# Last attention of a fused transformer kernel: turned scores in four pieces, weighted values by half of the heads, turned maxima copied by ScalarE

## The chip, the cores and the metric

One Trainium2 chip, one program on all 8 of its cores (two dies of four). Each core computes two of the 16 batch rows. The metric is device microseconds of the slowest core; the time of a kernel is the median of its runs.

## The reference

Four layers, each an attention over a shared context and a feed-forward part, are applied one after the other to `x` (16 x 56 tokens x 128). The change lies in the last attention:

```python
x = x + _L3_xattn_ref(_layernorm(x, axis=-1), ctx_1024, mask_BxS2_bk0, L3_xattn_W_Q, ...)

def _L3_xattn_ref(q_input, kv_input, key_padding_mask, W_Q, b_Q, W_K, b_K, W_V, b_V, W_O, b_O):
    D_MODEL = 128
    N_HEAD = 16
    D_H = D_MODEL // N_HEAD
    q = q_input @ W_Q + b_Q
    k = kv_input @ W_K + b_K
    v = kv_input @ W_V + b_V
    ...
    sim = jnp.einsum('bhqd,bhkd->bhqk', q, k) / jnp.sqrt(jnp.float32(D_H))
    mask = key_padding_mask[:, None, None, :]
    sim = jnp.where(mask, neg_inf, sim)
    attn = jax.nn.softmax(sim, axis=-1)
    out = jnp.einsum('bhqk,bhkd->bhqd', attn, v)
    out = out.transpose(0, 2, 1, 3).reshape(B, LQ, D_MODEL)
    return out @ W_O + b_O
```

For a core that is 2 batch rows x 16 heads of 8 features, 56 queries, 1500 keys.

## The kernel before

The stage is `attend_sets`. Its work is cut into eight groups, numbered n = 0 to 7: a batch row (`b`, two of them) times a set of four heads (`g = n % 4`). A group has 4 x 56 = 224 rows of scores (`SET_ROWS`), 1500 keys in 12 chunks of 125 (`CHUNKS`). Every engine runs a loop of ten steps (`GROUPS + LAG`), written out in full, and in step n three groups are in work:

- **Group n, the maxima.** TensorE's `rows(places)` computes scores with the queries on the partitions, six matmuls of 112 rows x 500 keys, each into a bank of PSUM (`PLACES`). VectorE's `tops` reduces each to its maximum (L2801), and then three small instructions put the negated maxima, in two parts, into `negs`.
- **Group n - 1, the exponentials.** TensorE's `maxima()` transposes `negs` into bank 6 (`OUT`); VectorE copies the three turned rows into partitions 96 to 98 of the queries `QB` (L2809), so that the next scores come out with the maximum already taken off. `turned(part)` computes the scores again, with the keys on the partitions, 12 matmuls of 125 x 224 in two parts of six, both into banks 3, 4 and 5; ScalarE's `powers(part)` takes the exponential of all three banks at once (L2704) into the buffer `P`. `turned` may write the banks when the exponential before it is done.
- **Group n - 2, the weighted values.** `values()` multiplies `P` with the values: for each of 12 chunks and each of four heads one matmul of 9 columns of weights (8 features and a one for the denominator) and 56 moving columns, the four heads into partitions 0, 32, 64 and 96 of bank 6 (L2613). ScalarE's `outputs()` copies the result (L2712).

TensorE's order in a step is: rows(0, 1), `maxima`, rows(2), the key projection (n = 0, 1, 2), the denominators' matmul (n = 7), the value projection (n = 2, 3, 5; into bank 5), rows(3), `turned(0)`, rows(4, 5), `values`, `turned(1)`. The value projection waits for the last exponential of the step before, since it writes bank 5; `turned(0)` waits in its fifth matmul until ScalarE's `values_out` (L2446) has emptied bank 5. ScalarE's order: `high_keys` (L2432), copies of denominators, `values_out`, `powers(0)`, `outputs`, `powers(1)`. VectorE's: the first maximum, the copy of the turned maxima, two maxima, `low_keys` (L2439, after `high_keys`), the other three. GpSimd lays out the queries of the second batch row. The sync engine moves keys. `keep_busy` (L115) is matmuls of the identity, without use but for the load.

Semaphores: `st_ps` counts parts of turned scores, `p_in` exponentials, `m_in` copied maxima, `o_ps` and `o_in` weighted values and their copies, `top_in` maxima, `v_ps` and `vh_in` the value projection and its copy, `t_ps` turned maxima, `negs_in` maxima ready to be turned. `maxima` waits for `o_in` too: the copied maxima and the weighted values share bank 6.

Of the kernel before, what the change touches and what calls it, by code (L numbers as in the profile page):

```python
# [41 lines left out]
SETS = 4  # L42
SET_ROWS = HEADS // SETS * TOK
VCOLS = 9
PART = CHUNKS // 2
SLOTS = 4
QUAD = 32
HIDDEN = -2.0 ** 126
# [30 lines left out]
def live(n, lag, total):  # L79
    return lag <= n < total + lag  # L80
# [139 lines left out]
class Kernel(Stack):  # L220
# [2229 lines left out]
    def attend_sets(self, s3):  # L2450
# [4 lines left out]
        READY, LAST = (SETS - 1) * TOK, SETS - 1  # L2455
        HROWS = SET_ROWS // 2
        PLACES = (0, 2, 7, 0, 2, 7)
        OUT = 6
        SIDE = 1
        self.stage = "l3att"  # L2460
        with ExitStack() as ctx:
# [69 lines left out]
            def _(pe):  # L2531
# [11 lines left out]
                def one(n, u):  # L2543
# [6 lines left out]
                    def rows(places):  # L2550
                        s = u // SETS
                        for p in places:
                            half, i = p // BANKS, p % BANKS
                            if p == 0:
                                pe.wait_ge(ks_in[s][g], n // UNROLL * 48 + 48)
                                if g == 0:
                                    pe.wait_ge(mask_in[s], n // UNROLL * 16 + 16)
                                if n == 0:
                                    pe.wait_ge(row_in, 32)
                                pe.wait_ge(qb_in, n + 1)  # L2560
                                if n != 0:
                                    pe.wait_ge(top_in, 6 * n - 2)
                            elif n > 0 or p >= 3:
                                pe.wait_ge(top_in, 6 * n + p - 2)
                            elif p == 2:
                                pe.wait_ge(blank, 1)
                            pe.matmul(PS[0:HROWS, PLACES[p], 0:BANK_KEYS],  # L2567
                                      QB[s][0:97, g, HROWS * half:HROWS * half + HROWS],
                                      KS[s][0:97, g, BANK_KEYS * i:BANK_KEYS * i + BANK_KEYS],
                                      start=True, stop=True).then_inc(sr_ps, 1)  # L2570

                    def turned(part):
                        s, a = (u - 1) % UNROLL // SETS, (u - 1) % SETS
                        if n == 1 and part == 0:
                            pe.wait_ge(ones_in, 32)
                        if part == 0:
                            pe.wait_ge(m_in, n)
                        if n - 1 + part > 0:
                            pe.wait_ge(p_in, 2 * n - 2 + part)
                        for k in range(PART):  # L2580
                            if k == 4 and part == 0:
                                if late:
                                    pe.wait_ge(vh_in, b * BANKS + BANKS)
                                if g >= 2 and more:
                                    pe.wait_ge(vh_in, b * BANKS + BANKS + g - 1)
                            at = CHUNK * (PART * part + k)
                            mm = pe.matmul(PS[0:CHUNK, 3 + k // 2, SET_ROWS * (k % 2):SET_ROWS * (k % 2) + SET_ROWS],
                                           KS[s][:, a, at:at + CHUNK], QB[s][:, a, :], start=True, stop=True)
                        mm.then_inc(st_ps, 1)

# [10 lines left out]
                        mm.then_inc(t_ps, 1)  # L2601


                    def values():
                        s, a = (u - 2) % UNROLL // SETS, (u - 2) % SETS
                        pe.wait_ge(m_in, min(n, GROUPS))
                        if n >= 4:
                            pe.wait_ge(o_in, n - 3)
                        pe.wait_ge(vh_in, (n - 2) // SETS * BANKS + BANKS)
                        pe.wait_ge(p_in, 2 * n - 2)  # L2610
                        for k in range(CHUNKS):
                            for h in range(SETS):
                                mm = pe.matmul(PS[QUAD * h:QUAD * h + VCOLS, OUT, 0:TOK],  # L2613
                                               VS[s][:, k, a, h, :], P[u % 2][:, k, TOK * h:TOK * h + TOK],
                                               start=k == 0, stop=k == CHUNKS - 1)
                        mm.then_inc(o_ps, 1)

                    now, then, before = live(n, 0, GROUPS), live(n, 1, GROUPS), live(n, 2, GROUPS)
                    if n == 1:
# [15 lines left out]
                    if weighs:  # L2635
                        pe.wait_ge(o_in, n - 3)
                        pe.matmul(PS[:, SIDE, 0:SET_ROWS], picked, OC[:, 0, :, :], start=True, stop=True
                                  ).then_inc(den_ps, 1)
                    if late or g >= 2 and more:
                        if n >= 2:  # L2640
                            pe.wait_ge(p_in, 2 * n - 2)
                        if late:
                            self.project_values(pe, s3, u // SETS, 2, 5)
                        else:
                            self.project_values(pe, s3, 1 - u // SETS, g - 2, 5)
                    if n == 0:
                        self.keep_busy(pe, 3, 1)
                    if now:
# [2 lines left out]
                        self.keep_busy(pe, 3, 2)  # L2651
                    if then:
                        turned(0)
                    if now:
                        rows((4, 5))
                    if n == GROUPS + 1:
                        pe.wait_ge(o_in, GROUPS - 1)
                        pe.wait_ge(den_in, 1)
# [2 lines left out]
                    if n == GROUPS + 1:  # L2661
                        self.keep_busy(pe, PLACES[0], 4)
                    if before:
                        values()
                    if then:
                        turned(1)

                picked = SEL[:, :, :].rearrange("p h c -> p (h c)")
                for n in range(GROUPS + LAG):
# [17 lines left out]
            @block.scalar  # L2687
            def _(act):
                act.wait_ge(xt_ps, 1)
                act.copy(XT[:, :], PS[:, 6, 0:128]).then_inc(xt_in, 1)  # L2690
                for i in range(SETS):
                    act.wait_ge(t2_in, i + 1)
                    act.copy(queries(i), wide(t2[i][:, :])).then_inc(qh_in, 1)

                def one(n, u):
                    b = n // SETS
                    s = (u - 1) % 2


                    def powers(part):  # L2700
                        act.wait_ge(st_ps, 2 * n - 1 + part)
                        if part == 0 and n >= 3:
                            act.wait_ge(o_ps, n - 2)
                        act.activation(  # L2704
                            P[s][:, PART * part:PART * part + PART, :].rearrange("p (i j) r -> p i (j r)", j=2),
                            PS[0:CHUNK, 3:6, 0:2 * SET_ROWS], ACT.Exp).then_inc(p_in, 1)


                    def outputs():
                        a = (u - 2) % SETS  # L2710
                        act.wait_ge(o_ps, n - 1)
                        act.copy(OC[:, bass.ds((n - 2) // SETS, 1), a, :], PS[:, OUT, 0:TOK].unsqueeze(1)  # L2712
                                 ).then_inc(o_in, 1)

                    g, more = u % SETS, n < GROUPS - SETS
                    if g < BANKS and more:
                        self.high_keys(act, s3, 1 - u // SETS, g, SIDE)
                    if n == 2 * SETS - 1:
                        act.wait_ge(den_ps, 1)
                        act.copy(den[:, :, :].rearrange("p g q -> p (g q)"), PS[:, SIDE, 0:SET_ROWS]  # L2720
                                 ).then_inc(den_in, 1)
                    if n == GROUPS + 1:
                        act.wait_ge(den_ps, 2)
                        act.wait_ge(inv_in, 2)
                        act.copy(den[:, 0:LAST, :].rearrange("p g q -> p (g q)"), PS[:, SIDE, 0:READY]).then_inc(den_in, 1)
                    if g >= 2 and more:
                        self.values_out(act, s3, 1 - u // SETS, g - 2, 5)
                    if g == 1 and SETS < n < GROUPS:
                        self.values_out(act, s3, u // SETS, 2, 5)
                    if live(n, 1, GROUPS):  # L2730
                        powers(0)
                    if live(n, 2, GROUPS):
                        outputs()
                    if live(n, 1, GROUPS):
                        powers(1)

                run_steps(GROUPS, LAG, UNROLL, one)
                act.wait_ge(zt_ps, 1)
                act.activation(ZT[:, :, 0:TOK], PS[:, 4, 0:OWN_TOK].rearrange("p (b q) -> p b q", q=TOK),
                               ACT.Identity, bias=cout[:, 0:1]).then_inc(zt_in, 1)  # L2740
# [39 lines left out]
            def _(v):  # L2780
# [11 lines left out]
                def one(n, u):  # L2792
# [10 lines left out]

                    if now:
                        tops((0,))
                    if live(n, 1, GROUPS):
                        a = (u - 1) % UNROLL
                        v.wait_ge(t_ps, n)
                        v.tensor_copy(QB[a // SETS][96:99, a % SETS, :],  # L2809
                                      PS[0:3, OUT, 256:256 + SET_ROWS]).then_inc(m_in, 1)  # L2810
                    if now:
                        tops((1, 2))
                    if g < BANKS and n < GROUPS - SETS:
# [114 lines left out]
```

## Time and profile before

| | us |
|---|---|
| median of 3 runs | 510.96 |
| runs | 506.91 to 511.22 |
| the profiled execution | 509.1 |
| its span on the slowest core | 507.4 |
| busy in it: TensorE, VectorE, ScalarE | 456.5, 359.6, 259.9 |
| the stage's ten steps in it | 421.5 to 474.8 |

The span runs from the first to the last instruction of the slowest core; 1.7 us of the execution's time lie around it. All eight cores lie between 504.2 and 507.4 us. Times in the rows are from the span's start. In a row of the timeline PE is a matmul, PEld its load of weights, DVE is VectorE, ACT ScalarE; a matmul in full float32 leaves two records.

### The profile page before, as it was taken

What the parts mean: (1) busy time and instruction counts of PE and PEld (TensorE: products, weight loads), DVE (VectorE), ACT (ScalarE), POOL (GpSimd) and SP (SyncE); (2) the same over time, 40 slices, a digit from 0 to 9 for tenths busy, and PEclk for the clock granted to TensorE, in tenths of its full rate; (3) what the DMA queues carried; (4) which work ended last, traced back from release to release, by engine and by line L of the source; (5) the groups of instructions that cost most, each with busy time, mean ns of one, the idle gap of its engine ahead of it and who ended that gap; (6) DMA issues with size and microseconds to landing.
All of it is one profiled execution on the core that took longest, in us unless ns stands there. A gap on an engine that the chain in (4) does not pass through costs nothing. (4 is left out here: it accounts for less than half of the span.)

```text
span 507.4 us, 10104 instructions; the slowest of 8 cores (504.2 to 507.4 us)
## 1 busy us (share of the span) xinstructions
PE 456.5 (90%) x3913; PEld 388.3 (77%) x3913; DVE 359.6 (71%) x892; ACT 259.9 (51%) x489; POOL 91.8 (18%) x125
## 2 busy tenths in 40 slices
PE   5989999999998789998889988899999869999894
PEld 4788879999786366787775977799999567777784
DVE  4369699996585678844688865888885737878345
ACT  2238778884413345553266933666554333555252
POOL 4034335510002000000021122351100414000110
PEclk9997999999998989999989999999999899999998
DMA  4132389999460579996100022490000381620000
GB/s 104 17 87 85 114 235 238 248 273 201 103 119 3 174 220 246 201 195 158 35 0 3 1 62 76 109 313 2 1 1 1 97 165 33 132 55 3 3 2 5
DMA packets 59886, 52.22 MB, mean 103 GB/s; under 512 B 9636, under 2 KB 53294, under 8 KB 59838
## 3 DMA queue, kind: packets, MB, share of 16 engines
q1 hardware_dynamic: 59306, 51.32, 41.6%
q8 instruction: 31, 0.51, 0.4%
q10 hardware_dynamic: 532, 0.26, 0.2%
q14 instruction: 17, 0.14, 0.1%
HBM read 46.72 MB, written 0.09 MB: 92 GB/s over the span
## 5 line engine op out<-in xcount | busy, mean ns | idle before, releaser
L115 PE MATMUL PS<-all_ident 128*128 128x128 f32 x626 | 81.9, 283 | 10.2 <-PEq L230 6.0
L115 PEld LDWEIGHTS PS<-all_ident 128*128 128x128 f32 x626 | 76.6, 197 | 12.3 <-issue 11.3
L868 DVE TENSOR_TENSOR l0f_hl<-l_P,l0f_hh 128x448 fp32r<-128x448 f32 x64 | 46.2, 769 | 6.6 <-ACT l0f_hh L811 6.0
L803 ACT ACTIVATE l_P<-PS,l_P 128x448 f32<-128x448 f32 x64 | 40.3, 640 | 13.5 <-PE PS L737 13.5
L1990 ACT CAST l2att_PT<-PS 125x512 fp32r<-125x512 f32 x42 | 21.9, 595 | 29.7 <-PE PS L1922 29.7
L2801 DVE TENSOR_REDUCE l3att_parts<-PS 112x1 f32<-112x500 f32 x48 | 30.2, 671 | 6.3 <-PE PS L2567 5.9
L811 ACT CAST l0f_hh<-l_P 128x448 fp32r<-128x448 f32 x64 | 34.6, 570 | 0.0
L2030 DVE TENSOR_REDUCE l2att_neg<-PS 128x1 f32<-128x1500 f32 x14 | 24.1, 1719 | 10.2 <-PE PS L1915 10.2
L1178 ACT ACTIVATE l_P<-l_P,l1c_small 128x500 f32<-128x500 f32 x24 | 16.8, 701 | 25.4 <-DVE l1c_small L1228 25.4
L2036 DVE TENSOR_TENSOR l2att_PT<-PS,l2att_PT 125x512 fp32r<-125x512 f32 x42 | 26.3, 681 | 2.4 <-ACT l2att_PT L1990 2.4
L735 PE MATMUL PS<-l_cTs 128*128 128x448 f32 x64 | 24.7, 385 | 0.6 <-ACT l_P L803 0.6
L752 PE MATMUL PS<-l0f_hh,l_cTs 128*128 128x448 f32 x64 | 24.1, 376 | 0.8 <-DVE l0f_hl L868 0.8
L736 PE MATMUL PS<-l_cTs 128*128 128x448 f32 x64 | 24.3, 380 | 0.0
L737 PE MATMUL PS<-l_cTs 128*128 128x448 f32 x64 | 24.3, 380 | 0.0
L831 POOL CAST l_cTs<-l0f_w 128x512 fp32r<-128x512 f32 x16 | 12.4, 774 | 63.6 <-PE PS L754 33.3
L754 PE MATMUL PS<-l0f_hh,l_cTs 128*128 128x448 f32 x64 | 23.5, 368 | 0.0
L753 PE MATMUL PS<-l0f_hl,l_cTs 128*128 128x448 f32 x64 | 23.5, 368 | 0.0
L1999 ACT ACTIVATE l_P<-PS,l2att_neg 128x1500 f32<-128x1500 f32 x14 | 21.5, 1538 | 3.3 <-DVE l2att_neg L2030 3.3
L833 POOL TENSOR_TENSOR l_cTs<-l0f_w,l_cTs 128x512 fp32r<-128x512 f32 x16 | 22.7, 1418 | 1.3
L1922 PEld LDWEIGHTS PS<-all_ident,l_P 128*125 128x125 f32 x168 | 20.2, 188 | 3.0 <-DVE l_P L2044 2.2
L1922 PE MATMUL PS<-all_ident,l_P 128*125 128x128 f32 x168 | 20.9, 274 | 1.2 <-DVE l_P L2044 1.2
L1959 PE MATMUL PS<-l2att_PT,l_cc 125*128 125x256 f32 x72 | 21.3, 296 | 0.2 <-issue 0.2
(589 smaller groups left out, 1150.2 us busy)
## 6 DMA issues: line engine op xcount, KB each, us to landing
all_stock<-in_ctxT SPq DMA_DIRECT2D x12, 750.0 KB, 8.2
l0f_w<-in_L_ffn_W SPq DMA_DIRECT2D x16, 256.0 KB, 4.1
all_stock<-in_L_ffn_w SPq DMA_DIRECT2D x16, 256.0 KB
l_spare<-in_ctx SPq DMA_DIRECT2D x6, 672.0 KB
l0f_GB<-l0f_gates SPq DMA_DIRECT2D x8, 448.0 KB, 7.0
l_cT<-in_ctxT SPq DMA_DIRECT2D x4, 750.0 KB, 7.9
l_W<-in_ctx SPq DMA_DIRECT2D x4, 672.0 KB
l_QC<-in_ctxT SPq DMA_DIRECT2D x2, 750.0 KB, 10.1
```

The costliest lines, as they stand in the source:

```text
L115: pe.matmul(self.PS[:, bank, 0:128], self.ident[:, :], self.ident[:, :], start=True, stop=True)
L735: pe.matmul(h, w1h[s][:, cols], tokens(XTh, half), start=True, stop=False)
L736: pe.matmul(h, w1h[s][:, cols], tokens(XTl, half), start=False, stop=False)
L737: pe.matmul(h, w1l[s][:, cols], tokens(XTh, half), start=False, stop=True).then_inc(h_ps, 1)
L752: pe.matmul(y, w2h[s][:, cols], hh[:, half, c, :], start=(c == 0), stop=False)
L803: act.activation(hf[i % RING], PS[:, c, 0:HALF_TOK], ACT.Gelu, bias=b1[:, e, c:c + 1]).then_inc(h_in, 1)
L811: act.copy(hh[:, half, c, :], hf[i % RING]).then_inc(hh_in, 1)
L868: v.tensor_tensor(hl[:, half, c, :], hf[i % RING], hh[:, half, c, :], ALU.subtract).then_inc(hl_in, 1)
L1922: mm = pe.transpose(PS[0:CHUNK, 3 * s1 + g, 128 * j:128 * j + 128], P[s1][:, at:at + CHUNK], ident[:, :])
L2030: v.tensor_reduce(neg[:, s:s + 1], E, XY_AXES, ALU.max, negate=True).then_inc(top_in, 1)
L2036: v.tensor_tensor(PT[:, 4 * g:4 * g + 4, at, 1, :], PS[0:CHUNK, 3 * s1 + g, :].rearrange("k (c r) -> k c r", r=128), PT[:, 4 * g:4 * g + 4 ...
L2801: v.tensor_reduce(parts[:, u % 2, half, i:i + 1], PS[0:HROWS, PLACES[p], 0:BANK_KEYS], X_AXIS, ALU.max, negate=True).then_inc(top_in, 1)
```

## The change

The exponentials of a group come in four pieces instead of two (`PIECES`: first chunk, number of chunks, first bank): four chunks in banks 3 and 4, two chunks in bank 5, and both again. `turned` and `powers` follow it. `values` is called twice, for heads 0 and 1 and for heads 2 and 3. The order in TensorE's step becomes: rows(0, 1), `maxima`, rows(2), key projection, denominators, rows(3), `turned(0)`, value projection, rows(4), `turned(1)`, rows(5), `turned(2)`, values of two heads, `turned(3)`, values of the other two. ScalarE copies the turned maxima, first thing in its step, `values_out` comes behind the first exponential, and `outputs` behind the last. VectorE loses its copy.

```diff
+        PIECES = ((0, 4, 3), (4, 2, 5), (6, 4, 3), (10, 2, 5))
@@ turned(part)
+                        first, count, bank = PIECES[part]
                         if part == 0:
                             pe.wait_ge(m_in, n)
-                        if n - 1 + part > 0:
-                            pe.wait_ge(p_in, 2 * n - 2 + part)
-                        for k in range(PART):
-                            if k == 4 and part == 0:
-                                if late:
-                                    pe.wait_ge(vh_in, b * BANKS + BANKS)
-                                if g >= 2 and more:
-                                    pe.wait_ge(vh_in, b * BANKS + BANKS + g - 1)
-                            at = CHUNK * (PART * part + k)
-                            mm = pe.matmul(PS[0:CHUNK, 3 + k // 2, SET_ROWS * (k % 2):SET_ROWS * (k % 2) + SET_ROWS],
+                        if n > 1 or part >= 2:
+                            pe.wait_ge(p_in, 4 * (n - 1) + part - 1)
+                        if part == 1:
+                            if late:
+                                pe.wait_ge(vh_in, b * BANKS + BANKS)
+                            if g >= 2 and more:
+                                pe.wait_ge(vh_in, b * BANKS + BANKS + g - 1)
+                        for k in range(count):
+                            at = CHUNK * (first + k)
+                            mm = pe.matmul(PS[0:CHUNK, bank + k // 2, SET_ROWS * (k % 2):SET_ROWS * (k % 2) + SET_ROWS],
                                            KS[s][:, a, at:at + CHUNK], QB[s][:, a, :], start=True, stop=True)
                         mm.then_inc(st_ps, 1)
@@ values
-                    def values():
+                    def values(heads):
-                        pe.wait_ge(m_in, min(n, GROUPS))
-                        if n >= 4:
-                            pe.wait_ge(o_in, n - 3)
-                        pe.wait_ge(vh_in, (n - 2) // SETS * BANKS + BANKS)
-                        pe.wait_ge(p_in, 2 * n - 2)
+                        if heads[0] == 0:
+                            pe.wait_ge(m_in, min(n, GROUPS))
+                            if n >= 4:
+                                pe.wait_ge(o_in, n - 3)
+                            pe.wait_ge(vh_in, (n - 2) // SETS * BANKS + BANKS)
+                            pe.wait_ge(p_in, 4 * (n - 1))
                         for k in range(CHUNKS):
-                            for h in range(SETS):
+                            for h in heads:
...
-                        mm.then_inc(o_ps, 1)
+                        if heads[-1] == SETS - 1:
+                            mm.then_inc(o_ps, 1)
@@ TensorE's step, behind the denominators
-                    if late or g >= 2 and more:
-                        if n >= 2:
-                            pe.wait_ge(p_in, 2 * n - 2)
-                        (project_values)
...
                     if then:
                         turned(0)
+                    if late or g >= 2 and more:
+                        pe.wait_ge(p_in, 4 * (n - 1))
+                        (project_values)
                     if now:
-                        rows((4, 5))
+                        rows((4,))
+                    if then:
+                        turned(1)
+                    if now:
+                        rows((5,))
+                    if then:
+                        turned(2)
...
                     if before:
-                        values()
+                        values((0, 1))
                     if then:
-                        turned(1)
+                        turned(3)
+                    if before:
+                        values((2, 3))
@@ ScalarE
                     def powers(part):
-                        act.wait_ge(st_ps, 2 * n - 1 + part)
+                        first, count, bank = PIECES[part]
+                        act.wait_ge(st_ps, 4 * n - 3 + part)
                         if part == 0 and n >= 3:
                             act.wait_ge(o_ps, n - 2)
                         act.activation(
-                            P[s][:, PART * part:PART * part + PART, :].rearrange("p (i j) r -> p i (j r)", j=2),
-                            PS[0:CHUNK, 3:6, 0:2 * SET_ROWS], ACT.Exp).then_inc(p_in, 1)
+                            P[s][:, first:first + count, :].rearrange("p (i j) r -> p i (j r)", j=2),
+                            PS[0:CHUNK, bank:bank + count // 2, 0:2 * SET_ROWS], ACT.Exp).then_inc(p_in, 1)
+                    def turned_maxima():
+                        a = (u - 1) % UNROLL
+                        act.wait_ge(t_ps, n)
+                        act.copy(QB[a // SETS][96:99, a % SETS, :], PS[0:3, OUT, 256:256 + SET_ROWS]
+                                 ).then_inc(m_in, 1)
@@ ScalarE's step
+                    if live(n, 1, GROUPS):
+                        turned_maxima()
                     (high_keys, copies of denominators)
+                    if live(n, 1, GROUPS):
+                        powers(0)
                     (values_out)
                     if live(n, 1, GROUPS):
-                        powers(0)
+                        powers(1)
+                        powers(2)
+                        powers(3)
                     if live(n, 2, GROUPS):
                         outputs()
-                    if live(n, 1, GROUPS):
-                        powers(1)
@@ VectorE's step, between the first and the second maximum
-                    if live(n, 1, GROUPS):
-                        a = (u - 1) % UNROLL
-                        v.wait_ge(t_ps, n)
-                        v.tensor_copy(QB[a // SETS][96:99, a % SETS, :],
-                                      PS[0:3, OUT, 256:256 + SET_ROWS]).then_inc(m_in, 1)
```

A name in brackets stands for code that is only moved.

## Rows read from the trace of the kernel before

**Rows 1.** Busy time by stretches, each one step: n = 3 and n = 6
```profile
core 4: us, PE busy (x) PEld busy (x) DVE busy (x) ACT busy (x) POOL busy (x), PEclk, DMA share, GB/s
...
438.29:444.56 6.27, 5.74 (x127) 4.55 (x126) 4.65 (x10) 3.37 (x4) 0.00 (x0) 1.00 1.02 212
...
456.15:461.48 5.33, 5.09 (x118) 3.66 (x117) 4.47 (x10) 2.79 (x3) 0.00 (x0) 1.00 0.01 3
```

**Rows 2.** Timeline of step n = 6: start, length, engine, line, operation, tiles, shape, count
```profile
456.15 0.28 PEld L2567 LDWEIGHTS PS<-l_cTs 97*112 97x112 f32 x2
...
456.68 0.68 DVE L2801 TENSOR_REDUCE l3att_parts<-PS 112x1 f32<-112x500 f32 x1 [0.87 <-PE PS L2567]
456.70 0.36 PE L2599 MATMUL PS<-all_ident,l3att_negs 112*3 112x112 f32 x2
...
457.39 0.38 DVE L2809 CAST l_cTs<-PS 3x224 fp32r<-3x224 f32 x1
457.41 0.17 PEld L2567 LDWEIGHTS PS<-l_cTs 97*112 97x112 f32 x1 [0.44 <-DVE l3att_parts L2801]
...
457.86 0.73 PEld L2587 LDWEIGHTS PS<-l_cTs 99*125 99x125 f32 x6 [0.28 <-DVE l_cTs L2809]
...
458.81 1.29 ACT L2704 ACTIVATE l3att_P<-PS 125x1344 f32<-125x1344 f32 x1 [1.07 <-PE PS L2587]
459.12 0.17 PEld L2567 LDWEIGHTS PS<-l_cTs 97*112 97x112 f32 x1 [0.41 <-DVE l3att_parts L2801]
...
459.54 1.37 PE L2613 MATMUL PS<-l_QC,l3att_VS 125*9 125x56 f32 x96
460.83 0.73 PEld L2587 LDWEIGHTS PS<-l_cTs 99*125 99x125 f32 x6
...
461.48 0.29 PEld L2567 LDWEIGHTS PS<-l_cTs 97*112 97x112 f32 x2
```

**Rows 3.** Layer one's matmuls into two halves in turn; eight into one place
```profile
227.70 0.27 PE L1097 MATMUL PS<-l_QC,l1c_PT 125*64 125x128 f32 x1
227.71 0.27 PE L1097 MATMUL PS<-l_c,l1c_PT 125*64 125x128 f32 x1
227.81 0.27 PE L1097 MATMUL PS<-l_QC,l1c_PT 125*64 125x128 f32 x1
...
L765 PE MATMUL PS<-all_ident,l_P x8: 273/273/273, 45.8 to 46.6; 128*8 128x128 f32 x8
```

**Rows 4.** Timeline of step n = 3: the value projection and its copy
```profile
439.93 0.95 PEld L2422 LDWEIGHTS PS<-l3att_wv,l_cT 128*125 128x125 f32 x8 [0.82 <-ACT l3att_P L2704]
...
441.11 0.59 ACT L2446 COPY l3att_VS<-PS 125x512 f32<-125x512 f32 x1 [1.23 <-PE PS L2422]
```

**Rows 5.** Timeline of the end of step 1 and of step n = 2
```profile
429.50 0.74 DVE L2439 SCALAR_TENSOR_TENSOR l3att_kl<-PS,l3att_bk,l3att_kh 128x500 fp32r<-128x500 f32 x1
...
432.50 0.35 PE L2599 MATMUL PS<-all_ident,l3att_negs 112*3 112x112 f32 x2
...
433.76 1.03 PE L2422 MATMUL PS<-l3att_wv,l_cT 128*125 128x128 f32 x8
...
433.96 0.68 ACT L2432 ACTIVATE l3att_kh<-PS,l3att_bk 128x500 fp32r<-128x500 f32 x1 [0.70 <-PE PS L2415]
```

**Rows 6.** Timeline of steps 6 and 7: two short copies of ScalarE
```profile
460.98 0.21 ACT L2712 COPY l3att_OC<-PS 128x56 f32<-128x56 f32 x1 [0.87 <-PE PS L2613]
...
463.05 0.34 ACT L2720 COPY l3att_den<-PS 128x224 f32<-128x224 f32 x1
```

**Rows 7.** Timeline of steps 8 and 9
```profile
467.44 0.12 PEld L2599 LDWEIGHTS PS<-all_ident,l3att_negs 112*3 112x3 f32 x2 [0.54 <-issue]
...
468.68 0.74 PEld L2587 LDWEIGHTS PS<-l_cTs 99*125 99x125 f32 x6
...
471.63 0.30 PEld L2659 LDWEIGHTS PS<-l3att_OC,l3att_SEL 128*128 128x128 f32 x2
...
473.33 0.74 PEld L2613 LDWEIGHTS PS<-l3att_P,l3att_VS 125*9 125x9 f32 x56 [0.45 <-issue]
```

## What the change is predicted to do

> **What bounds the kernel now.** I read three views, in this order. The busy time in stretches cut at each step of `attend_sets` [rows 1] shows that only this stage is touched and what a step costs: a plain step (n = 6; n = 4 and 7 are the same to 0.01 us) takes 5.33 us, one that also projects values 6.27 (n = 3; n = 5 takes 6.26). The stage is no engine's sum: in the plain step PE shows work for 5.09 us, DVE 4.47, ScalarE 2.79. The granted clock is 1.00, the level of 2.4 GHz, in every step, so no term below is about the clock. The timeline of one plain step [rows 2] then shows what sets its 5.33 us. The reader is to follow one chain, 0 being the first score matmul at 456.15: the first maximum runs on DVE from 0.53 to 1.21; DVE's cast of the turned maxima follows, 1.24 to 1.62; `turned(0)` starts on PE at 1.71; `rows(4, 5)` end the wait for DVE at 2.97; `values` starts at 3.39, `turned(1)` at 4.68, the next step's `rows` at 5.33. From 2.97 on PE is never without work. So whatever is added to PE behind 2.97 lengthens the step by its full length.
>
> Third, the timeline of a matmul of layer one that writes two halves of the partitions in turn [rows 3], for the price of the part that I think decides.
>
> **Weighted values by half of the heads.** The four heads write to partitions 0, 32, 64, 96. Before, they take turns: 12 chunks x 4 heads x 2 records = 96 records of 56 columns between 459.54 and 460.83, 1.29 us [rows 2]. What do two heads in turn cost? With one group of columns a 128-column record follows the last after some 0.11 us (eight records from 45.8 to 46.6); with two groups in turn, two such records start together and the next pair 0.11 us later [rows 3]. So a group takes one record per 0.11 us, and groups run side by side. Scaled to 56 columns that is 0.048 us. If the 96 records went two at a time they would need 48 x 0.048 = 2.3 us; four at a time it is 24 x 0.048 = 1.16. The measured 1.29 says four at a time, with 0.13 for entry and exit. `values((0, 1))` issues 24 records to each of two groups: still 24 turns, so 1.29 us for half of the work. With `turned(3)`, which uses the whole width, between the halves, they can't run beside each other. **Each `values` becomes 2.58 us, +1.29 on PE, eight times.** Bounds: nothing (a half costs half, 0.65) and 1.16 or 1.37 (the row's full length with its drain) per half.
>
> The Trainium skill has a rule that would give the other end: "TensorE: Matmul & The Clock Gate", section "Back-to-back issue gap", has matmuls of 1 to 64 columns follow each other at a floor of about 25 ns, however few columns they have. With 48 matmuls in 1.29 us the mean here is 27 ns, so the whole loop could be at that floor, and a half would then cost 24 x 27 ns = 0.65 us. The pairs of the layer-one rows speak against it, as they go by group.
>
> **Turned scores and exponentials in four pieces.** The twelve matmuls stay: six take 0.65 us (460.83 to 461.48), 0.108 each [rows 2]. The exponentials go from 2 x 1344 to 2 x (896 + 448) elements a partition. From 0.34 us for a copy of 224 and 1.29 for 1344 [rows 2, 6] a line gives 0.85 ns an element and 0.15 fixed: 0.91 and 0.53, together 2.88 against 2.58. Bounds by the nearest rows: 0.59 (512 elements, [rows 4]) to 1.29 for the 896. ScalarE's sum, with the new copy (0.34, the 224-element row; it was 0.38 on DVE) and the outputs (0.21), is 3.4 us, or 4.0 with `values_out`: hidden under PE's step. What is not hidden is the first piece, since `turned(2)` writes the banks that it reads.
>
> **Turned maxima on ScalarE.** The transposes end at 457.06 [rows 2], so ScalarE copies from 0.95 to 1.29. Then `turned(0)` no longer waits for it, but for `rows(3)`, queued ahead of it, which waits for the first maximum (1.26, [rows 2]) and takes 0.39 (0.17 of weights, then 500 columns). So the removed cast gains 1.71 - 1.65 = 0.06 us here. DVE is relieved of 0.38 us a step, for which nobody waits any more. The copy stands behind the previous step's last exponential and outputs on ScalarE, and the transposes wait for these outputs: they end some 0.35 us into the step, when the transposes start anyway. Where the halves were cheap, this cover would be gone and it would cost 0.1.
>
> **A plain step after** (n = 4, 6, 7): `turned(0)` 1.65 to 2.08; exponential, by the row's distance of 0.95 from weights to Exp [rows 2] less two matmuls, 2.38 to 3.29; meanwhile rows(4), `turned(1)` and rows(5) end at 2.8, and PE waits; `turned(2)` 3.34 to 3.77; half to 5.06; `turned(3)` to 5.28; half to 6.57. Against 5.33: **+1.24, times three, 3.7**.
>
> **A step that projects values** (n = 3, 5). The projection moves from ahead of rows(3) behind `turned(0)`, which ends its wait for the last exponential (0.8 us of PE's wait before 439.93, [rows 4]). But `values_out` is now queued behind the first exponential, and `turned(1)` and all after it wait for that. Projection, eight records of 128 columns at 0.11 [rows 3], 2.08 to 2.95; `values_out` could start 1.18 after its begin [rows 4], at 3.26, and does at 3.30, to 3.89; `turned(1)` 3.94 to 4.16; rows(5) to 4.40; `turned(2)` to 4.83; half 6.12; `turned(3)` 6.34; half 7.63. Against 6.27: **+1.36, twice, 2.7**. The wait gained is given back at `values_out`.
>
> **n = 2.** Step 1 gains nothing: its maxima end behind `low_keys` (429.50), which waits for ScalarE's `high_keys`, and so the transposes of step 2 stay at 432.50 [rows 5]. rows(3) now starts where the projection did (433.76), `turned(0)` ends at 434.40, `high_keys` at 434.64 [rows 5], first exponential 434.70 to 435.61, `values_out` to 436.21, then as above 436.48, 436.72, 437.15, 438.44, 438.66, 439.95. The next step began at 438.29 [rows 1]: **+1.7**.
>
> **n = 8 and 9.** In times of before: the transposes start 0.2 earlier than 467.44 [rows 7], as DVE is early now; the busy matmuls keep `turned(0)` 1.24 behind, at 468.48 to 468.91; exponential to 470.10; `turned(2)` 470.58; half 471.87; `turned(3)` 472.09; half 473.38; outputs (0.15 behind, 0.21 long, [rows 6]) 473.74. For these waits the denominators' matmul, 471.63 before, now at 473.78; busy matmuls 1.25; the last `values`, nothing between its halves, 475.03 to 477.61. Before: 473.33 + 1.29 = 474.62 [rows 7]. **+3.0**. What follows hangs on its outputs.
>
> **Sum**: 3.7 + 2.7 + 1.7 + 3.0 = 11.1 us. The profiled execution took 509.1 us (span 507.4 and 1.7 around it): 520.2. The median of the runs, 510.96, would give 522. I say 521.
>
> **The rivals.**
> - *A half costs half*: the matmuls go by a floor each. Sixteen halves at 0.65 take 10.3 us off the sum: +0.8, so some 510. For it: 1.29 us over 48 matmuls is 27 ns, which could be such a floor. Against: in [rows 3] two groups side by side keep the pitch that one group has, so it is the group that sets it. It decides if a half stays under 0.92 us (0.8 + 16 x 0.27 = 5.1). The Trainium skill's floor of the section named above is this rival's rule. Chance 0.10; not slower.
> - *The halves cost 1.29, but half of it is absorbed*, since PE waits 0.55 us before `turned(2)` in the plain step and would find work there: 8 x 0.65 = +5, so 514. Against: PE's queue is in order, and `values` stands behind `turned(2)`. Chance 0.06.
> - *Cadence falls to DVE's*: 4.47 - 0.38 = 4.1 us of work in a plain step, with halves at 0.65 and the first exponential done before rows(5): 0.8 in three steps, 0.6 in three: -4, so 505. It needs `turned(0)` 0.5 us earlier than the first maximum allows. Chance 0.02.
> - *Dear pieces*: an 896-element exponential near 1.29 and 0.1 us at each of 16 changes between whole width and groups: 8 x 0.38 + 1.6 = +4.6 more, 526. Chance 0.08.
>
> **How the numbers follow.** The forecast has 0.74, and by itself 517 to 524: 16 x 0.13 less where a half takes 1.16, and 506.9 to 511.2 as the runs' base. From 515 to 527 the range leaves out the three rivals below and little of the rest. About 1% (5.1 us) is what a measurement of this kernel can tell from no change; beyond 516.1 lie the forecast and the dear pieces: slower 0.82; within it the first two rivals: 0.16; faster 0.02.
>
> **What would show it.** In the changed kernel's profile: 48 records of a half between some 1.2 and 1.3 us, pairs 0.049 apart (0.65 us: I am wrong, and the time is near 510); a plain step of 6.6; exponentials of 0.9 and 0.5; ScalarE idle; `turned(2)` waiting for the first exponential; `turned(1)` waiting for `values_out` at n = 2, 3, 5; the stage's end some 11 us later and nothing different behind it. A plain step below 5.9 with halves of 1.2 would mean that my chain is wrong.

## The result and the profile after

The changed kernel takes 522.43 us (median of runs from 520.13 to 523.79) against 510.57 of the kernel before (four runs, 506.91 to 511.22): the ratio is 1.0234, 95% interval 1.0198 to 1.027, 11.9 us slower. The forecast was 521 in a range of 515 to 527. A few runs of a kernel come out up to 8 per cent slower than its others; the result has none of them, and every median and ratio below leaves them out.

The page of the profile, span and busy time:

```profile
span 521.5 us, 10123 instructions; the slowest of 8 cores (517.3 to 521.5 us)
...
PE 465.0 (89%) x3913; PEld 396.5 (76%) x3913; DVE 356.7 (68%) x884; ACT 264.7 (51%) x513; POOL 91.2 (17%) x125
```

PE shows 8.5 us more than the 456.5 of before. The number of its instructions is the same, 3913: the same matmuls keep it busy longer. VectorE has the eight copies less, ScalarE these and 16 exponentials more. The span is 14.1 us longer than the 507.4 of before; 1.7 of it lie ahead of the stage, in code that did not change, so the medians' 11.9 is the number to keep.

Busy time in stretches (columns as in [rows 1]). The first begins at the transposes of step n = 2; then come the steps 3 to 7, step 7 up to the transposes of step 8; the last stretch goes from there to the start of the last copy of outputs:

```profile
434.23:442.00 7.77, 7.23 (x125) 5.89 (x125) 4.69 (x10) 4.47 (x7) 0.56 (x1) 1.00 0.59 118
442.00:449.83 7.83, 7.15 (x128) 5.85 (x124) 4.18 (x9) 4.02 (x7) 0.00 (x0) 1.00 0.84 181
449.83:456.60 6.77, 6.38 (x120) 5.05 (x116) 3.99 (x9) 3.36 (x6) 0.00 (x0) 1.00 0.01 2
456.60:464.43 7.83, 7.15 (x128) 5.85 (x125) 4.18 (x9) 4.01 (x7) 0.00 (x0) 1.00 0.01 2
464.43:471.22 6.79, 6.38 (x120) 5.05 (x116) 3.99 (x9) 3.35 (x6) 0.00 (x0) 1.00 0.01 2
471.22:478.37 7.15, 6.57 (x122) 5.36 (x118) 5.45 (x11) 3.91 (x8) 0.71 (x2) 1.00 0.01 2
478.37:489.05 10.68, 9.54 (x226) 8.56 (x226) 1.20 (x1) 3.65 (x7) 0.54 (x1) 1.00 0.01 2
```

A plain step went from 5.33 us to 6.79, the step with a value projection from 6.27 to 7.83 [rows 1]. The granted clock is 1.00 here too. VectorE works 3.99 us in a plain step of 6.79: it waits for PE.

The timeline of step n = 6, the same step as in [rows 2] (L2588 is `turned`, L2615 `values`, L2715 the exponential, L2823 the maxima, L2600 the transposes):

```profile
464.43 0.27 PEld L2567 LDWEIGHTS PS<-l_cTs 97*112 97x112 f32 x2
...
464.95 3.61 DVE L2823 TENSOR_REDUCE l3att_parts<-PS 112x1 f32<-112x500 f32 x6 [2.69 <-PE PS L2567]
464.98 0.35 PE L2600 MATMUL PS<-all_ident,l3att_negs 112*3 112x112 f32 x2
...
465.69 0.17 PEld L2567 LDWEIGHTS PS<-l_cTs 97*112 97x112 f32 x1 [0.43 <-DVE l3att_parts L2823]
465.78 0.64 PEld L2588 LDWEIGHTS PS<-l_cTs 99*125 99x125 f32 x4
...
466.65 1.35 ACT L2715 ACTIVATE l3att_P<-PS 125x896 f32<-125x896 f32 x2 [0.95 <-PE PS L2588]
...
467.62 0.51 PEld L2588 LDWEIGHTS PS<-l_cTs 99*125 99x125 f32 x4 [0.59 <-ACT l3att_P L2715]
...
468.25 1.19 PEld L2615 LDWEIGHTS PS<-l_QC,l3att_VS 125*9 125x9 f32 x48
...
468.35 0.92 ACT L2715 ACTIVATE l3att_P<-PS 125x896 f32<-125x896 f32 x1 [0.35 <-PE PS L2588]
...
469.53 0.29 PEld L2588 LDWEIGHTS PS<-l_cTs 99*125 99x125 f32 x2
...
469.94 1.19 PEld L2615 LDWEIGHTS PS<-l_QC,l3att_VS 125*9 125x9 f32 x48
...
470.05 0.54 ACT L2715 ACTIVATE l3att_P<-PS 125x448 f32<-125x448 f32 x1 [0.77 <-PE PS L2588]
...
471.22 0.27 PEld L2567 LDWEIGHTS PS<-l_cTs 97*112 97x112 f32 x2
```

Each half, 48 records instead of 96, runs from 468.25 to 469.53 and from 469.94 to 471.22: 1.28 us, as long as all four heads before (459.54 to 460.83, [rows 2]). `turned(2)` waits 0.59 us for the first exponential. `turned(3)`, two matmuls, holds PE from 469.53 to 469.94.

In step n = 3, where the projected values are copied (L2445) behind the first exponential:

```profile
444.20 0.92 ACT L2715 ACTIVATE l_QC<-PS 125x896 f32<-125x896 f32 x1 [0.94 <-PE PS L2588]
...
445.09 0.59 ACT L2445 COPY l3att_VS<-PS 125x512 f32<-125x512 f32 x1
...
445.78 0.29 PEld L2588 LDWEIGHTS PS<-l3att_QB,l3att_KS 99*125 99x125 f32 x2 [0.83 <-ACT l_QC L2715]
```

PE's 0.83 us is put down to the exponential, but that was over at 445.12; `turned(1)` waited for the copy, which ended at 445.68.

And at the end, steps 8 and 9 (compare [rows 7]):

```profile
478.37 0.09 PEld L2600 LDWEIGHTS PS<-all_ident,l3att_negs 112*3 112x3 f32 x2 [0.47 <-ACT l3att_OC L2730]
...
486.64 2.19 PEld L2615 LDWEIGHTS PS<-l3att_P,l3att_VS 125*9 125x9 f32 x96
...
489.05 0.21 ACT L2730 COPY l3att_OC<-PS 128x56 f32<-128x56 f32 x1 [2.89 <-PE PS L2615]
```

The last `values`, with nothing between its halves, takes 2.4 us to its copy, where 473.33 to 474.79 were 1.46 before.

### The profile page after: what moved, and what is told of

Read it like the earlier page. It is cut to its first block and busy times, and to the rows that moved or that the text cites. A ratio compares the mean times of both kernels' runs of the same rounds, so it can differ in the third digit from the quotient of the medians.

```text
span 521.5 us, 10123 instructions; the slowest of 8 cores (517.3 to 521.5 us)
## 1 busy us (share of the span) xinstructions
PE 465.0 (89%) x3913; PEld 396.5 (76%) x3913; DVE 356.7 (68%) x884; ACT 264.7 (51%) x513; POOL 91.2 (17%) x125
## 5 line engine op out<-in xcount | busy, mean ns | idle before, releaser
L114 PE MATMUL PS<-all_ident 128*128 128x128 f32 x626 | 83.8, 287 | 10.6 <-PEq L229 6.4
L114 PEld LDWEIGHTS PS<-all_ident 128*128 128x128 f32 x626 | 78.5, 201 | 12.8 <-issue 11.9
L2823 DVE TENSOR_REDUCE l3att_parts<-PS 112x1 f32<-112x500 f32 x48 | 29.6, 670 | 16.2 <-PE PS L2567 16.2
L734 PE MATMUL PS<-l_cTs 128*128 128x448 f32 x64 | 23.6, 369 | 0.9 <-ACT l_P L802 0.8
L830 POOL CAST l_cTs<-l0f_w 128x512 fp32r<-128x512 f32 x16 | 11.9, 741 | 65.3 <-PE PS L753 33.3
L735 PE MATMUL PS<-l_cTs 128*128 128x448 f32 x64 | 23.2, 363 | 0.0
L736 PE MATMUL PS<-l_cTs 128*128 128x448 f32 x64 | 23.2, 363 | 0.0
```

The source lines that it names most:

```text
L114: pe.matmul(self.PS[:, bank, 0:128], self.ident[:, :], self.ident[:, :], start=True, stop=True)
L734: pe.matmul(h, w1h[s][:, cols], tokens(XTh, half), start=True, stop=False)
L2823: v.tensor_reduce(parts[:, u % 2, half, i:i + 1], PS[0:HROWS, PLACES[p], 0:BANK_KEYS], X_AXIS, ALU.max, negate=True).then_inc(top_in, 1)
```

## Experiments

A time in us swings by a few tenths of a per cent from run to run; the stage's own length hardly does. So beside the ratio each row here has the time from the stage's first score matmul to the start of the last copy of outputs, on the slowest core of its profile (less what its first step, which does the same work in all, took beyond 4.06 us). Ratios are to runs of the kernel before that were taken with the experiment; their median is 509.80 us for 1 to 4 and 510.01 for 5 to 8.

| | time, us | ratio, 95% interval | stage, us | to before |
|---|---|---|---|---|
| before | 510.57 | | 53.3 | |
| the change | 522.43 | 1.0234 (1.0198 to 1.027) | 65.8 | +12.5 |
| 1 whole values in the change | 513.47 | 1.0074 (1.0049 to 1.01) | 57.4 | +4.2 |
| 2 halves alone | 517.52 | 1.0148 (1.0104 to 1.0192) | 60.9 | +7.6 |
| 3 halves by chunks in the change | 513.53 | 1.0087 (1.0057 to 1.0116) | 56.8 | +3.5 |
| 4 ScalarE's copy alone | 510.03 | 1.0003 (0.9979 to 1.0027) | 53.2 | -0.1 |
| 5 one head at a time | 534.68 | one run | 76.6 | +23.4 |
| 6 outputs early | 510.6 | 1.0022 (0.9987 to 1.0057) | 54.2 | +1.0 |
| 7 values in the gap | 511.30 | 1.0029 (0.9995 to 1.0062) | 53.7 | +0.4 |
| 8 gap and free bank | 507.07 | 0.9943 (0.9916 to 0.9969) | 50.6 | -2.7 |

The theory: a run over two heads costs as much as one over four, since each group of columns (one for each head) takes one record after the other at a pace of its own, whatever the other groups do. The rivals: each matmul takes a fixed least time; the pieces and their waits cost; cutting the run costs, however it is cut.

**1. Whole values in the changed kernel.**

```diff
-                        values((0, 1))
+                        values((0, 1, 2, 3))
                     if then:
                         turned(3)
-                    if before:
-                        values((2, 3))
```

> The changed kernel with one part undone: the weighted values of all four heads in one run, ahead of turned(3); the four pieces, the order of the rest and ScalarE's copy stay. Theory (a half of the heads costs as much as all four): the second run of 1.28 us goes from each of eight steps, and with it one change from groups to full width (0.1): 8 x 1.38 = 11.0 us off 522.4, about 511.5; a run of 96 records takes 1.3 us, a plain step 5.4. Rival (the pieces and their waits are what costs): the time stays above 518.

513.47 us. 8.4 of the stage's 12.5 us go with the halves, less than the 11.0 expected: a plain step takes 5.62, not 5.4. The profile shows what is left in the next plain step, whose first score matmul began at 457.61:

```profile
457.81 0.54 ACT L2713 ACTIVATE l_QC<-PS 125x448 f32<-125x448 f32 x1 [0.80 <-PE PS L2588]
...
458.25 0.20 ACT L2728 COPY l3att_OC<-PS 128x56 f32<-128x56 f32 x1
458.50 0.09 PEld L2600 LDWEIGHTS PS<-all_ident,l3att_negs 112*3 112x3 f32 x2 [0.71 <-ACT l3att_OC L2728]
```

The transposes wait for the outputs' copy, which stands behind the fourth exponential. In the change itself the second half of the values covers this. So a wait appears that the halves had hidden, and experiment 6 takes it away.

**2. The halves alone**, in the kernel before, nothing between them.

```diff
+                        for heads in ((0, 1), (2, 3)):
-                        for k in range(CHUNKS):
-                            for h in range(SETS):
+                            for k in range(CHUNKS):
+                                for h in heads:
...
```

> The kernel before with one part done alone: the weighted values first of heads 0 and 1, then of heads 2 and 3, with nothing between. Theory: 48 pairs at 0.049 us instead of 24 rounds of four: each run takes 2.36 to 2.41 us (as in step 9 of the changed kernel) instead of 1.29, on PE's path in eight steps: +8 x 1.05 = +8.4, about 519. Rival (matmuls go at a floor each, and halving costs only because turned(3) stands between): no change, 510 to 511.

517.52 us, +7.6 in the stage, where 8.4 were expected. PE in one step:

```profile
455.60 2.35 PE L2614 MATMUL PS<-l3att_P,l3att_VS 125*9 125x56 f32 x96
457.89 0.92 PE L2587 MATMUL PS<-l_cTs 99*125 99x224 f32 x6
```

2.29 us from the first record to the next matmul instead of 1.29, with the same 96 records. A least time for each matmul can't do this: the matmuls are the same, and only the order of the heads is changed.

**3. Halves by chunks in the changed kernel**: the same cut, the same `turned(3)` in it, but four heads in turn.

```diff
-                        for k in range(CHUNKS):
-                            for h in heads:
+                        for k in chunks:
+                            for h in range(SETS):
...
-                        values((0, 1))
+                        values(range(0, CHUNKS // 2))
                     if then:
                         turned(3)
                     if before:
-                        values((2, 3))
+                        values(range(CHUNKS // 2, CHUNKS))
```

> The changed kernel with its values cut otherwise: the first half is chunks 0 to 5 of all four heads, the second chunks 6 to 11, with turned(3) between as in the change. Theory (what counts is how many groups of columns are in turn): 12 rounds of four per half, 0.6 to 0.65 us, so as fast as with whole values but for one more change of width of 0.1 to 0.2 us a step: 512 to 513. Rival (cutting the run in two and putting full-width matmuls between is what costs): as the changed kernel, above 519.

513.53 us; the stage is 9.0 us shorter than in the change. Weights of the two halves, `turned(3)` between, and the next step:

```profile
461.33 0.61 PEld L2615 LDWEIGHTS PS<-l_QC,l3att_VS 125*9 125x9 f32 x48
...
462.04 0.29 PEld L2588 LDWEIGHTS PS<-l_cTs 99*125 99x125 f32 x2
...
462.44 0.61 PEld L2615 LDWEIGHTS PS<-l_QC,l3att_VS 125*9 125x9 f32 x48
...
463.15 0.27 PEld L2567 LDWEIGHTS PS<-l_cTs 97*112 97x112 f32 x2
```

0.71 us for a half with its way out, against 1.28. The cut is in the same place and the same two matmuls stand in it; it is the two idle groups that cost.

**4. ScalarE's copy alone**, in the kernel before, first in ScalarE's step.

```diff
+                    if live(n, 1, GROUPS):
+                        a = (u - 1) % UNROLL
+                        act.wait_ge(t_ps, n)
+                        act.copy(QB[a // SETS][96:99, a % SETS, :], PS[0:3, OUT, 256:256 + SET_ROWS]
+                                 ).then_inc(m_in, 1)
...
```

VectorE's copy goes.

> The kernel before with one part done alone: the turned maxima copied by ScalarE, first thing in its step. Theory: ScalarE is still at the second exponential of the step before, which ends 1.59 us into the step, so the copy ends at 1.95 instead of 1.62: turned(0) 0.3 us later in steps 4, 6 and 7 and nothing in those that wait for the exponential anyway: +1, about 511.5. Rival (VectorE's 0.38 us a step are on the path): -0.38 x 6 = -2.3, about 508.

510.03 us, no change. The time alone would also allow the 1 us more that was expected, but the stage is 0.1 us shorter, so both readings miss. In a plain step that began at 457.16:

```profile
457.47 1.29 ACT L2704 ACTIVATE l_QC<-PS 125x1344 f32<-125x1344 f32 x1 [0.61 <-PE PS L2587]
...
458.78 0.33 ACT L2719 CAST l_cTs<-PS 3x224 fp32r<-3x224 f32 x1
459.17 0.73 PEld L2587 LDWEIGHTS PS<-l_cTs 99*125 99x125 f32 x6 [0.56 <-ACT l_cTs L2719]
```

The copy did come behind the exponential, and `turned(0)` at 2.01 us instead of 1.71, as expected. But the step took 5.26, not 5.6: without the cast VectorE's other maxima end 0.38 earlier, and `rows(4, 5)`, which waited for them before, follow `turned(0)` at once. The late start and the wait that it replaces cancel.

**5. One head at a time**, in the kernel before.

```diff
+                        for heads in ((0,), (1,), (2,), (3,)):
...
```

The loops below it are those of experiment 2.

> The kernel before with the weighted values one head at a time, four runs of 24 records with nothing between. Theory (a group of columns takes one record of 56 columns per 0.049 us, and only groups in turn run side by side): 96 x 0.049 = 4.7 us per values instead of 1.29, records 0.049 apart; eight times +3.4 = +27, about 537. Rival (a floor per matmul with little to do with groups): 1.3 to 2.4 us, at most 520.

534.68 us, one run; +23.4 in the stage, where 27 were expected. In one step:

```profile
465.38 4.16 PEld L2614 LDWEIGHTS PS<-l3att_P,l3att_VS 125*9 125x9 f32 x96 [0.37 <-issue]
...
469.64 0.73 PEld L2587 LDWEIGHTS PS<-l_cTs 99*125 99x125 f32 x6
```

Four, two and one group in turn: 1.29, 2.29, 4.26 us for the same 96 records. The fewer groups in turn, the longer, nearly in proportion. 4.26 is below 96 x 0.049 = 4.70, as consecutive heads overlap for a moment where one ends and the other begins.

In all these runs a group also adds into one place, so no run parts the group from the place. The value projection speaks against the place: each two of its eight full-width records have a place of their own, and the eight still take 0.95 us to load [rows 4], some 0.11 a record.

**6. Outputs early**: experiment 1, and the outputs' copy ahead of the fourth exponential.

```diff
                         powers(2)
-                        powers(3)
                     if live(n, 2, GROUPS):
                         outputs()
+                    if live(n, 1, GROUPS):
+                        powers(3)
```

> Whole values ahead of turned(3), as in the first run, and one thing more: ScalarE's outputs stand ahead of the fourth exponential instead of behind it. Theory (what is left of the loss there is outputs: the transposes of the next maxima start 1.0 us into a plain step instead of 0.33): they start at 0.4 to 0.5, a plain step goes from 5.62 to 5.35, steps 8 and 9 from 8.86 to 8.2, together 2.5 us: about 511. Rival (the rest lies in the pieces): 513 to 514 as in the first run.

510.6 us. The stage loses 3.2 of the 4.2 us that were left, more than the 2.5 expected. A plain step takes 5.32; its start:

```profile
463.10 0.21 ACT L2728 COPY l3att_OC<-PS 128x56 f32<-128x56 f32 x1 [0.41 <-PE PS L2615]
...
463.48 0.54 ACT L2713 ACTIVATE l3att_P<-PS 125x448 f32<-125x448 f32 x1 [0.17 <-PE PS L2588]
...
463.74 0.36 PE L2600 MATMUL PS<-all_ident,l3att_negs 112*3 112x112 f32 x2
```

So what is left of the change with whole values and the outputs early, the four pieces and ScalarE's copy among it, costs 1.0 us in the stage; the time in us (ratio 1.0022, 0.9987 to 1.0057) can't tell that from nothing.

**7. Values in the gap**: in the change, whole values ahead of `turned(2)`, the outputs ahead of the third exponential.

```diff
-                    if then:
-                        turned(2)
...
                     if before:
-                        values((0, 1))
+                        values((0, 1, 2, 3))
                     if then:
+                        turned(2)
                         turned(3)
-                    if before:
-                        values((2, 3))
...
                         powers(1)
-                        powers(2)
-                        powers(3)
                     if live(n, 2, GROUPS):
                         outputs()
+                    if live(n, 1, GROUPS):
+                        powers(2)
+                        powers(3)
```

> The changed kernel with the values of all four heads in one run ahead of turned(2), where PE waits for the first exponential, turned(2) and turned(3) behind it, and ScalarE's outputs ahead of the third exponential. Theory: the 0.6 us of waiting is filled, and outputs no longer hold the next maxima back: a plain step 5.1 to 5.2 against 5.33 before; steps with a value projection 6.6 against 6.27, since turned(1) still waits for values_out behind the first exponential; steps 8 and 9 0.7 shorter; together some 510, as before. Rival (the pieces themselves cost, in waits and in ScalarE's time): as with whole values ahead of turned(3), 513 to 514.

511.30 us, as the kernel before: plain steps 5.09 and 5.11, steps with a value projection 6.75 and 6.74, near what was expected (5.1 to 5.2 and 6.6). In a plain step that began at 459.89 the copy of the maxima is what is late now, behind the last two exponentials of the step before:

```profile
459.98 1.35 ACT L2712 ACTIVATE l_QC<-PS 125x896 f32<-125x896 f32 x2 [0.39 <-PE PS L2588]
...
461.36 0.33 ACT L2720 CAST l_cTs<-PS 3x224 fp32r<-3x224 f32 x1
461.74 0.51 PEld L2588 LDWEIGHTS PS<-l_cTs 99*125 99x125 f32 x4 [0.42 <-ACT l_cTs L2720]
```

**8. Gap and free bank**: experiment 7, the value projection of steps 3 and 5 in bank 1 (`turned(1)` no longer waits for its copy there), and the fourth exponential behind the next step's copy of maxima.

```diff
+                    elif g == BANKS and more:
+                        pe.wait_ge(kl_in, b * BANKS + 2 * BANKS)
+                        self.project_values(pe, s3, 1 - u // SETS, g - 2, SIDE)
...
                         turned_maxima()
+                    if live(n, 2, GROUPS):
+                        powers(3, n - 1, 1 - s)
...
```

> The version with values in the gap, and two waits less: in steps 3 and 5 the value projection goes to bank 1, which is free there, so that neither it nor turned(1) waits for the exponentials' bank; and ScalarE takes the fourth exponential of a step behind the turned maxima of the next. Theory: steps 3 and 5 take 5.9 instead of 6.6, a plain step 5.0: 2 us less than with values in the gap, about 508, below the kernel before. Rival (PE's path goes through other waits there): no change against values in the gap.

507.07 us, ratio 0.9943 (0.9916 to 0.9969): faster than the kernel before, by half a per cent. A plain step takes 4.80 us and a step with a value projection 5.6, each 0.2 to 0.3 below what was expected. One plain step:

```profile
455.35 0.29 PEld L2567 LDWEIGHTS PS<-l_cTs 97*112 97x112 f32 x2
...
456.38 0.33 ACT L2720 CAST l_cTs<-PS 3x224 fp32r<-3x224 f32 x1
...
456.76 0.59 PEld L2585 LDWEIGHTS PS<-l_cTs 99*125 99x125 f32 x4
...
458.21 1.20 PEld L2612 LDWEIGHTS PS<-l_QC,l3att_VS 125*9 125x9 f32 x96 [0.24 <-issue]
...
460.15 0.28 PEld L2567 LDWEIGHTS PS<-l_cTs 97*112 97x112 f32 x2
```

The copy of maxima ends at 1.36 us into the step, `turned(0)` starts at 1.41, and the values fill the time from 2.86 us on, where `turned(2)` waited for the first exponential in the change. Two things were changed at once; a plain step, which projects no values, has only the new place of the fourth exponential, and goes from 5.11 to 4.80.

## Why the prediction came out as it did

- **A half costs what the whole did.** Forecast 1.29 us, measured 1.28, and this is the cause of most of the loss: taking the halves away gives back 8.4 to 9.0 of the 12.5 us (experiments 1 and 3), doing them alone costs 7.6 (experiment 2). I named `turned(3)` as what keeps the halves from running beside each other, but with nothing between they still take 2.29 us: the order of the heads is enough. The rival of a floor per matmul is out: it would have left a half at 0.65 us, but a half takes 53 ns a matmul (1.28 us over 24), and one head at a time 89 (4.26 over 48). That floor, some 25 ns for 1 to 64 columns, is what the Trainium skill states on its page "TensorE: Matmul & The Clock Gate", section "Back-to-back issue gap"; the trace does not agree for these float32 matmuls where fewer than four heads are in turn. Whether the 27 ns of four heads also touch it no run here shows.
- **The step's chain.** The waits stood as worked out: `turned(0)` 1.35 us after the first score matmul's weights against my 1.65, but its first matmul waits for `rows(3)`, and the first exponential starts at 2.22 against 2.38; `turned(2)` at 3.19 (3.34), first half 3.82 (3.77), second 5.51 (5.28), next step 6.79 (6.57). The exponentials, 0.92 and 0.54, lie on the line drawn through two rows (0.91 and 0.53).
- **The term that was mis-sized** is the change between whole width and groups, which the sum put at nothing. "half to 5.06; `turned(3)` to 5.28" gave two matmuls 0.22 us, and they hold PE for 0.41; `turned(2)` got 0.43 and holds it for 0.63. Here is PE alone, `turned(3)` and the half behind it in step n = 6, and then `turned(3)` in experiment 1, where it stands behind a run in groups too, but a full-width `rows` follows:

```profile
469.53 0.37 PE L2588 MATMUL PS<-l_cTs 99*125 99x224 f32 x1
469.74 0.27 PE L2588 MATMUL PS<-l_cTs 99*125 99x224 f32 x1
469.94 0.22 PE L2615 MATMUL PS<-l_QC,l3att_VS 125*9 125x56 f32 x2
...
462.91 0.37 PE L2588 MATMUL PS<-l_cTs 99*125 99x224 f32 x1
463.12 0.27 PE L2588 MATMUL PS<-l_cTs 99*125 99x224 f32 x1
463.23 0.39 PE L2567 MATMUL PS<-l_cTs 97*112 97x500 f32 x1
```

In a row of full-width matmuls each starts 0.11 us behind the last. Behind a run in groups the first takes 0.21, and ahead of one the last takes 0.20, against 0.11 ahead of `rows`. So a change costs 0.1 us in either direction. In `turned(2)` it is the way into the groups, and the first matmul behind its wait takes 0.21 as well. The rival of dear pieces had that price, 0.1 at each of 16 changes; its other half, an exponential near 1.29, did not come. The Trainium skill, "TensorEngine Tiling (Array Packing)", section "Key Properties", says that a change of tiling mode drains the engine; the 0.1 us at each change here agree.
- **The sum.** These 0.4 us, less the 0.15 by which `turned(2)` starts earlier, leave the 0.2 by which each step lies above the forecast: 6.77 to 6.79 for 6.57, 7.83 for 7.63. Step 2 grew by 1.98 us (from its transposes on) for 1.7. The last two steps grew by 3.1 for 3.0, which is luck in part: counted from the end of step 7 the last `values` start 0.44 later than worked out, and take some 2.3 instead of 2.58. Over steps 2 to 9 the stage grew by 12.5 us where the sum said 11.1. One rival's price was a slip: 514 for half-absorbed halves adds 5 to 509.1 and leaves out the 0.8 us of the other terms.
- **n = 2 and the steps with a value projection.** The transposes of step 2 stayed where `low_keys` had them, 434.23 against 432.50 in a stage that began 1.72 later (the slowest core is another one). `turned(1)` waited for `values_out` as forecast.
- **A cover that I priced wrongly.** "Where the halves were cheap, this cover would be gone and it would cost 0.1." In experiment 3 the halves are cheap and the cover stays: the transposes begin 0.55 us into a plain step (458.08, from 457.53), as in the change. It is gone where all values run ahead of `turned(3)`, as in experiment 1: there the outputs wait for the fourth exponential, not for the values, the transposes wait 0.71 us for their copy, and experiment 6 gives back 3.2 us. So the rival of cheap halves would have come out near 513.5 (experiment 3), not at 510: the changes of width cost, and a half with its way out takes 0.71 us, not 0.65.
- **VectorE's 0.38 us.** Nobody waits for them in the change, as forecast. In experiment 4 they were worth 0.3 us a step, and paid for the copy's delay; my expectation there missed this.

## What to carry to other kernels

A loop of narrow matmuls that write to different column groups went as fast here as there were groups in turn (1.29, 2.29 and 4.26 us): cut such a loop along the sum (chunks), not along the groups (heads). Before a loop is split to fill a wait, try to put the whole loop into the wait. Experiment 7 does only that, with the outputs early, and is no faster than the kernel before, as the copy of maxima came late; experiment 8, with more waits taken away, is. And a copy that frees a bank belongs ahead of a long instruction that nobody waits for yet, on the same engine's queue: 3.2 us in experiment 6.

## What the runs showed that was not expected

- One head after the other without a gap is not four times a single run: 4.26 us instead of 4.70, and two halves back to back 2.29 instead of 2.35 (48 x 0.049). Records of the next head start before the last ones of the head before are through: in experiment 5 six records are under way in the 0.1 us from 465.90, and ten in that from 466.50, where a head ends.
- Two full-width matmuls between two runs in column groups hold TensorE 0.41 us, where each such matmul takes 0.108 in a row of them: 0.1 for the way out of the groups, 0.1 for the way in.
- The stage's length repeats to 0.1 us between the eight cores, 53.23 to 53.31 us in the kernel before and 65.74 to 65.80 in the change, where the cores' spans lie up to 4 us apart. Small terms were told apart by it.
